# Retention stage: k transposes and first scores of the next unit ahead of a unit's last outputs

## What was changed

The two transposes of k and the first scores of unit u+1 no longer open unit u+1. They stand in unit u ahead of its last item: behind "spread" of unit u-1, and ahead of the last two projections of unit u+2 (where there are any) and of the outputs of item 3. The first unit keeps its own where they were. Since the list is shared, ScalarE's copy of the transposes and VectorE's masking of these scores move along with them, and the users of the two PSUM banks follow each other in another order.

```diff
         if u < UNITS:
-            ev += [("kt", u), ("s", u, 0), ("u", u)]
+            ev += [("kt", u), ("s", u, 0)] * (u == 0) + [("u", u)]
             for i in range(len(ITEMS)):
                 if i + 1 < len(ITEMS):
                     ev.append(("s", u, i + 1))
+                elif u + 1 < UNITS:
+                    ev += [("kt", u + 1), ("s", u + 1, 0)]
                 if u + AHEAD < UNITS:
                     ev += inputs(u + AHEAD)[i]
                 ev.append(("o", u, i))
```

## The computation

```python
q, k = xpos_apply(q, downscale=False), xpos_apply(k, downscale=True)   # 8 heads of 16
retention = jnp.einsum('bhid,bhjd->bhij', q, k) * dk ** (-0.5)
retention = retention * mask[None]                                     # causal decay
out = jnp.einsum('bhij,bhjv->bhiv', retention, v)                      # v: 8 heads of 32
g = out.transpose(0, 2, 1, 3).reshape(B * T, H, dv)
normed = ((g - g.mean(-1, keepdims=True)) / jnp.sqrt(var + GN_EPS)).reshape(B, T, V)
gated = jax.nn.silu(hidden_states @ w_g + b_g) * normed
proj = gated @ w_p + b_p
```

## Where the time went without the edit

| | us |
|---|---|
| median of 3 runs | 466.62 (464.94 to 469.03) |
| the profiled execution's own time | 464.19 |
| its span in the profile | 462.1 |
| TensorE busy in the span | 404.0 (87%) |
| VectorE busy | 282.1 (61%) |
| ScalarE busy | 247.7 (54%) |
| GpSimd busy | 112.1 (24%) |

### One profiled run, no edit

How to read it: one execution, slowest core, us unless ns; L and a number is a source line. 1 busy time by engine, 2 the same in 40 slices (tenths; PEclk the granted TensorE clock), 3 DMA queues, 4 the chain that set the end, 5 groups by cost and what they waited for, 6 DMA issues and landing times. The chain is left out here.

```text
span 462.1 us, 9238 instructions
## 1 busy us (share of the span) xinstructions
PE 404.0 (87%) x3422; PEld 238.2 (52%) x3422; DVE 282.1 (61%) x699; ACT 247.7 (54%) x495; POOL 112.1 (24%) x152
## 2 busy tenths in 40 slices
PE   5788798899989999999689899989899989779990
PEld 4565455556555656555353632374555556563330
DVE  7846655466737485564345548589546486763846
ACT  6333545557556566655466866576532522225664
POOL 8370605816070240600011000004732112200000
PEclk9998899899999999999799999989999999999996
DMA  7795874466865677568121040000000000003003
GB/s 222 208 223 145 248 197 131 123 152 196 225 193 120 158 230 240 146 149 265 55 72 52 1 91 1 1 0 1 1 1 0 1 2 1 2 7 84 1 0 92
DMA packets 38044, 46.68 MB, mean 101 GB/s; under 512 B 4976, under 2 KB 28912, under 8 KB 37424
## 3 DMA queue, kind: packets, MB, share of 16 engines
q1 hardware_dynamic: 37136, 45.31, 35.9%
q10 hardware_dynamic: 864, 0.79, 0.6%
HBM read 25.93 MB, written 18.58 MB: 96 GB/s over the span
## 5 line engine op out<-in xcount | busy, mean ns | idle before, releaser
L794 ACT ACTIVATE a_probs<-a_st 128x512 f32<-128x512 f32 x192 | 106.9, 605 | 62.3 <-PE a_st L843 35.4
L689 DVE TENSOR_REDUCE a_mx<-a_work 128x2 f32<-128x512 f32 x128 | 83.7, 686 | 36.2 <-PE a_work L929 36.0
L929 PE MATMUL a_work<-a_kst,a_qbd 128*128 128x256 f32 x256 | 61.5, 326 | 2.0 <-DMA a_qbd<-scratch_parts 1.2
L610 POOL TENSOR_SCALAR w_rest<-const,a_own_head 128x256 f32<-128x256 f32 x56 | 50.8, 928 | 43.7 <-PE a_work L826 21.1
L843 PE MATMUL a_st<-a_qbd,a_kst 128*128 128x512 f32 x128 | 52.8, 430 | 9.9 <-DMA a_qbd<-a_mrow 5.7
L929 PEld LDWEIGHTS a_work<-a_kst,a_qbd 128*128 128x128 f32 x256 | 43.3, 195 | 32.3 <-DVE a_mx L689 20.6
L863 PE MATMUL a_pv<-a_probs,a_vx 128*32 128x256 f32 x512 | 42.2, 402 | 0.1
L620 POOL TENSOR_TENSOR a_o_nrm<-a_o_val,a_o_rec 128x512 f32<-128x512 f32 x7 | 9.0, 1279 | 117.6 <-DMA a_o_rec<-scratch_r 66.7
L843 PEld LDWEIGHTS a_st<-a_qbd,a_kst 128*128 128x128 f32 x128 | 24.4, 198 | 14.9 <-DMA a_qbd<-a_mrow 7.1
L1591 DVE TENSOR_TENSOR r_masked<-r_s,const 128x1024 f32<-128x1024 f32 x16 | 19.4, 1214 | 18.6 <-PE r_s L1725 18.6
L847 PE MATMUL a_st<-a_qbd,a_kst 128*128 128x512 f32 x64 | 27.7, 467 | 1.3 <-DMA a_qbd<-a_mrow 0.9
(11 more groups left out here) (211 smaller groups left out, 731.7 us busy)
## 6 DMA issues: line engine op xcount, KB each, us to landing
a_kst<-scratch_parts SPq DMA_DIRECT2D x16, 512.0 KB, 4.5
a_qbd<-scratch_parts SPq DMA_DIRECT2D x32, 128.0 KB, 4.3
a_qbd<-scratch_parts SPq DMA_DIRECT2D x32, 120.0 KB, 5.8
scratch_o<-a_o_raw SPq DMA_DIRECT2D x7, 512.0 KB, 2.8
scratch_parts<-a_khi SPq DMA_DIRECT2D x12, 256.0 KB, 3.0
scratch_parts<-a_qhi SPq DMA_DIRECT2D x12, 256.0 KB, 4.1
f_xp<-ln_xt SPq DMA_DIRECT2D x4, 512.0 KB, 5.3
a_o_rec<-scratch_r SPq DMA_DIRECT2D x7, 256.0 KB, 3.5
```

What stands on the lines that cost most here:

```text
L610: ins = nc.gpsimd.tensor_scalar(kbd[:, h, :], k_all[:, at:at + HT], own_head[:, h:h + 1], None, ALU.mult)
L689: nc.vector.tensor_reduce(mx[:, AJ * qt + j:AJ * qt + j + 2, g], bank[:, :].rearrange("p (h k) -> p h k", h=2), AX_X, ALU.max).then_inc(ma ...
L794: nc.scalar.activation(probs[n % 4][:, 512 * half:512 * (half + 1)], st[m % 3][:, :], ACT.Exp, scale=A_SCALE).then_inc(probs_ready, 1)
L929: ins = pe.matmul(bank[:, HT * i:HT * (i + 1)], q[:, g, j + i, at:at + P], k[:, g, HT * b:HT * (b + 1)], start=True, stop=True)
```

## Measured

New time over old: 1.0105, so slower.

| | before | changed |
|---|---|---|
| median, us (4 runs each) | 465.78 (462.26 to 469.03) | 470.91 (469.30 to 470.97) |
| ratio, 95% interval | | 1.0105 (1.0063 to 1.0147) |
| profiled execution's time / span | 464.19 / 462.1 | 470.95 / 468.8 |
| TensorE busy in the span | 404.0 | 412.2 |
| mean granted clock of TensorE | 0.970 | 0.951 |

The account below looks back on a forecast made before the run. The prediction took TensorE to bound retention, so only its idle time could be won. Terms of 0, +0.5 and 0 to +0.6 us were taken as about +0.6 on 466.6, giving 467.2 us, range 465.0 to 469.4.

Parts of the forecast that it names:

- the sum of +0.6 us: Retention: 0 at the second unit, +0.5 us in the third, 0 to +0.6 at two handovers, on 466.6 us.
- No gain at the second unit's bank wait: In the second unit the moved transposes take the bank in turn and wait as long as the gate projection, 0.91 us.
- The bank wait in the third unit: Third unit's last outputs: queued behind transposes whose bank VectorE reads only behind the mask, a loss of about 0.5 us.
- The handover waits: At two handovers the first outputs still wait for r_kv, about 0.5 to 0.8 us each, in place of 0.45.
- The strongest way to be slower: All three handovers: transposes meet an unread bank, holding outputs 1.6 us each, 471.4 us; over 1% slower had chance 0.06.

## Afterwards

### Why the prediction was wrong

The changed kernel took 470.91 us where 467.2 (465.0 to 469.4) was forecast, and was slower by 1.05% (0.63% to 1.47%) where a difference within 1% had 91% of the chances. The main cause within the change is the third handover, from the third unit to the fourth: the transposes of k that were pulled ahead wait 1.69 us for their PSUM bank and hold up the outputs behind them, which waited 1.09 us before. The copy of the state makes TensorE wait 0.80 us at this handover and at the second, in place of 0.45. With these waits alone the retention stage took 72.17 us, where it took 71.13 before. On top of that, both profiles of the changed kernel have one more stretch at half clock, in retention or in the coupled stage behind it, worth 1.55 to 1.7 us. From the first scores to the end of the span the two profiles took 135.4 and 135.6 us, against 132.9 before: 2.5 and 2.7 us more.

The rest of the first measurement is spread of the launches. In the profiled launch 4.2 of the 6.7 us lay ahead of the first scores of retention, where both kernels run the same instructions, at a mean granted clock of 0.95 against 0.97. Twelve more launches of the changed kernel had a median of 468.22 us, beside 465.81 of before, a ratio of 1.0083 (1.0050 to 1.0115). That median lies inside the forecast's range, but the sum of +0.6 us falls short of the loss by that set as well.

- **No gain at the second unit's bank wait: right.** It was forecast that the transposes would inherit the wait of the gate projection, and it is 0.91 us in both. With the first two handovers changed alone, the stage took 71.31 us against 71.13 before.
- **The bank wait in the third unit: right in mechanism and size.** A loss of about 0.5 us was forecast, because the transposes reuse a bank that VectorE reads only behind the mask for which the outputs waited. The wait grew from 1.09 to 1.69 us. With the moved work put behind the outputs it was 1.09 us again.
- **The handover waits: right in mechanism, at the upper end in size.** Forecast were waits of 0.5 to 0.8 us in place of 0.45, and they measured 0.80, twice. The growth of 2 x 0.35 = 0.7 us stands in the sum as 0 to 0.6 us; by the forecast's own waits it would be 0.1 to 0.7. With VectorE copying the state ahead of the statistics they were gone, and the stage took 70.43 us.
- **The sum of +0.6 us: the step that failed.** The prediction counted TensorE's waits and nothing else, and its terms allowed 0.5 to 1.1 us, of which it took nearly the lowest. The waits without a drop of the clock cost 72.17 - 71.13 = 1.04 us in the stage. What the sum had no term for is the clock. Where it dropped in the stage, the stage took 73.72 us in place of 72.17, that is 1.55 us more: the transposes of the norm took 1.12 us in place of 0.66, and the projection 2.86 in place of 1.95. With the third handover alone changed the drop came at the same place, and the stage took 73.58 us. In a second launch of the changed kernel it came 14 us behind the stage, and from the stage to the end of the span that launch took 63.4 us in place of 61.7.
- **The strongest way to be slower: wrong in mechanism.** It had the transposes hold ready outputs behind an unread bank at all three handovers, for 1.6 us each. They did so once, for 1.69 us; at the second handover they only took over the wait of 0.91 us, and at the first they did not wait. That 471.4 us was near the first median is luck.
- **The range: too narrow above.** It took the spread from three runs. The 12 later launches of the changed kernel have a mean of 468.7 us and the 23 of before beside them one of 465.7, so the change costs about 3.0 us, give or take 1.3 (twice the standard error of the two means), and not the 5.1 between the first two medians. Over the eight profiles the first scores of retention started between 328.3 and 334.3 us, though all of them run the same code up to there.

What remains open is what makes the clock fall. The Trainium skill, "TensorE: Matmul & The Clock Gate", section "A second HAM failure mode: psum-queue depth-cycling", tells of a kernel in which short idle stretches between groups of matmuls make the clock go back and forth between its two levels. This case agrees in part. The stage's clock dropped behind waits of 0.80 and 1.69 us in one launch, and behind 0.45 and 1.69 with the third handover alone. It did not drop behind the same 0.80 and 1.69 us in a second launch, nor with 1.69 us alone, nor before with 0.45 and 1.09. The Trainium skill, in the same page's Part 1, says of a kernel's first matmuls, before the clock has risen, that how many are slow differs from run to run. Here it is a drop in mid-kernel that differs, at 388.4 us in one launch of the changed kernel and at 416.6 us in the other.

Nor does the amount of waiting settle it. Five of the eight profiles had a drop in the stage or within 17 us behind it. Four of these have more waiting in the stage than before, but the fifth, with the wait filled by matmuls, has less; and with the first two handovers changed alone there was more waiting and no drop. The mean granted clock of whole launches points both ways too: 0.956 over the 12 later launches of the changed kernel and 0.962 over the 23 of before beside them, but 0.957 with the third handover alone and 0.958 before beside it. With one or two profiles of each kernel, a link between the waits and the extra drop is suggested, not shown.

### What to carry to other kernels

In a list of work that an in-order engine walks through, work pulled ahead into a wait helps only if it is ready there by itself: look up who last used its buffer or bank, and when that one is read, or it will stand in front of work that is ready. Where TensorE is the engine that bounds the kernel and its granted clock drops here and there in the profile, leave room in the sum for one stretch more at the lower level (1.5 us here), and take the range from the spread of many launches. When a wait's named releaser is "issue", look for the operation on another engine that ends a tenth of a microsecond ahead of it, and move that operation to see whether the wait goes.

### What the runs showed of the hardware

Beside the last 10 us of the span, TensorE's granted clock fell to half for about 3.4 or 6.8 us at a time, five times in the profile of before and eight times in that of the changed kernel. In the retention stage it fell although no wait there was longer than 1.69 us. Ahead of the first scores of retention, the same instructions took between 328.3 and 334.3 us from launch to launch. Twelve calls of the 128x128 matmul on fp32 data held TensorE for 2.79 us and are 24 matmuls in the trace.
